# A graph attention layer and a routed feed-forward layer on one core: VectorE's queue in tiles 0 and 1, put in another order

## The chip, the cores and the metric

The kernel runs on one core of a Trainium2 chip. The metric is the device time of one execution in microseconds. Five engines work beside each other, each with its own queue that it works off strictly in order: TensorE (PE in the profile, its weight loads PEld), VectorE (DVE), ScalarE (ACT), GpSimd (POOL) and SyncE (SP), which here issues the DMAs. They wait for each other only on semaphores.

## The reference, cut to what matters

`x` is 1354 x 256 and `adj` a 0/1 matrix of 1354 x 1354. All is float32.

```python
inp = layernorm(x)
h = inp @ W;  Wh1 = h @ a[:256];  Wh2 = h @ a[256:]
e = leaky_relu(Wh1 + Wh2.T, 0.2)
attention = softmax(where(adj > 0, e, -1e12), axis=1)
negative  = -softmax(where(adj > 0, -e, -1e12), axis=1)
x = x + elu(concatenate([attention @ inp, negative @ inp], 1) @ wtrans)

flat = layernorm(x) * ln_scale + ln_bias
out_shared = swiglu(flat @ shared_in_w.T) @ shared_out_w.T + shared_out_b
# group by argmax of 2 logits, the top 2 of its 4 experts, weights comb, counts cnt
h_expert = swiglu(flat @ expert_in_w.T)
routed = cnt @ expert_out_bias + sum_e comb[:, e] * (h_expert @ expert_out_weight[e].T)
x = x + out_shared + routed
```

## The kernel before, in words

**Tiles.** The rows of the output are worked in 11 tiles (T = 11) of 124 rows. For each tile there is an attention part and, one tile later, a feed-forward part. The attention part of a tile goes over the 11 blocks of 128 columns in three units (UNITS: 4, 4 and 3 blocks). Matrix products are made in float16 with a high and a low part of each operand, so most tensors come with a second one that holds what the first rounded off: `v_hi` and `v_lo` (the values), `p_hi` and `p_lo` (the probabilities), `flat_hi` and `flat_lo`, `h_hi` and `h_lo`, and the weights.

**One tile's attention.** ScalarE makes the mask `madj` (`mask`). VectorE takes the row maxima of both signs (`prepare_max(t, 0)` and `prepare_max(t, 1)`, L935) and from them a shift per row (`prepare_shift`, five small instructions, L943 to L949, into `mcol`). TensorE transposes it (`mrow_part`), ScalarE copies it (`mrow_copy`), and TensorE adds shift and mask in PSUM (`shifts(t, u)`, L1295). VectorE adds ScalarE's `ramp` (`scores(t, u)`, L962, two instructions, one per sign). ScalarE takes the exponential and its high part (`exps` L667, `highs` L672), GpSimd subtracts for the low part (`lows`, L545), TensorE multiplies with the values (`attend`, L1307 and L1308 with the high part, L1312 with the low one). The three banks of `shifts` are shared: `shifts(t, u)` waits for all scores ahead of it. VectorE then ends the tile: `tail_start` (divide, L970 to L980), ScalarE's `elu_part` (L681), `tail_middle` (L985 to L991), GpSimd's `rstd` (L524), and `tail_end` (L997), which writes `y`.

**One tile's feed-forward part.** TensorE transposes `y` (`flat_transposes`, L1320), ScalarE scales it (`flat_part`, with `lnsb`), GpSimd makes its low part (`flat_low`). TensorE makes the gate's logits (`gate_logits`, L1326) and the two hidden layers (`hidden(t, 0)` shared, `hidden(t, 1)` experts, L1348). VectorE copies the logits out of PSUM (`gate_start`, L1006, which signals `gl_done`; `hidden(t, 1)` waits for it, since it writes that bank), works out the routing (`gate`, `gate_end`) and the activations (`swiglu`, L1050 and L1054). TensorE makes `counts`, `shared_out` and four `expert_pair`s; VectorE adds them up (`add_shared`, `add_pair`).

**The start.** Tiles 0 and 1 share their time with two things. One is the values: TensorE's `v_tile(j)` for 11 blocks, ScalarE's `v_high(j)` (L654) and VectorE's `v_low(j)` (L1149). A bank is used again after its `v_low`: `v_tile(7)` waits for `v_low(3)`, `v_tile(10)` for `v_low(6)` and for the mean of the rows (`mean`, L1156 to L1161), `mrow_part(1)` for `v_low(9)`, `attend(0, 2)` for `v_low(10)`. The other is the weights: 14 pieces of 512 KB go through 6 buffers of `stage`. ScalarE makes a high part (`weight_hi(n)`, L612), VectorE the low one (`weight_lo(n)`, L838); pieces 2, 3 and 5 are GpSimd's alone, and of pieces 10 and 12 ScalarE makes two passes (`weight_scaled`) and GpSimd the low part. Piece n is loaded when the low part of piece n - 6 is done. Pieces 1 to 4 are the weights of `hidden`, 5 that of `shared_out`, 6 to 13 those of the experts.

All orders are written out by hand. VectorE's is the list at L1163 to L1201, then its `first_tile` (L1084), then `tile(t)` for the rest. TensorE's `first_tile` is at L1417, ScalarE's list at L773 to L823, GpSimd's at L566 to L593, SP's loads at L424 to L440.

Of the kernel before, what the change touches and what calls it, by code (L numbers as in the profile page):

```python
# [23 lines left out]
ALU = mybir.AluOpType  # L24
# [21 lines left out]
def gnn_moe_kernel(nc, x, adj, gat_w, gat_a, wtrans, ln_pair, sh_in, sh_out, sh_out_b,  # L46
# [33 lines left out]
    with ExitStack() as ctx:  # L80
# [516 lines left out]
        def _(act):  # L597
# [11 lines left out]
            def weight_hi(n):  # L609
                src, hi, _ = weights[n]  # L610
                act.wait_ge(staged[n % STAGES], 16 * (n // STAGES + 1))
                nc.scalar.activation(flat_free(hi), stage[:, n % STAGES, :], ACT.Copy, scale=W_SCALE).then_inc(w_hi, 1)  # L612
# [39 lines left out]
            def v_high(j):  # L652
                act.wait_ge(v_mm, j + 1)
                nc.scalar.activation(v_hi[:, j, :, 0:C], v_ps[j].rearrange("p (s c) -> p s c", s=2), ACT.Copy,  # L654
                                     scale=V_SCALE / (X_SCALE * W_SCALE)).then_inc(vh_done, 1)
# [8 lines left out]
            def exps(t, u):  # L664
                act.wait_ge(z_done, 2 * (NU * t + u + 1))
                pr = scored(prob[:, u % 2], t, u)
                nc.scalar.activation(pr, pr, ACT.Exp).then_inc(exp_done, 1)  # L667
# [129 lines left out]
            highs(0, 1)  # L797
            v_high(7)
            v_high(8)
            exps(0, 2)  # L800
            highs(0, 2)
            v_high(9)
            v_high(10)
            ramps(1, 0, 4)
            mrow_copy(1)
            weight_hi(1)
            ramps(1, 4, 8)
            exps(1, 0)
            highs(1, 0)
# [17 lines left out]
        def _(dve):  # L827
# [7 lines left out]
            def weight_lo(n):  # L835
                _, hi, lo = weights[n]
                dve.wait_ge(w_hi, BY_ACT_DVE.index(n) + 1)
                nc.vector.scalar_tensor_tensor(out=flat_free(lo), in0=stage[:, n % STAGES, :], scalar=W_SCALE, in1=flat_free(hi),  # L838
                                               op0=ALU.mult, op1=ALU.subtract).then_inc(w_lo, 1)
# [85 lines left out]
            def prepare_start(t):  # L925

                prep.tile(t)
                dve.wait_ge(madj_ready, t + 1)
# [73 lines left out]
            def gate_start(t, logit_ps):  # L1002

                gates_c.tile(t)
                dve.wait_ge(logits, t + 1)
                nc.vector.scalar_tensor_tensor(out=gl[:, :], in0=logit_ps, scalar=1.0 / X_SCALE, in1=gate_bias[:, :],  # L1006
                                               op0=ALU.mult, op1=ALU.add).then_inc(gl_done, 1)

            def gate(t):

                dve.wait_ge(gl_done, t + 1)
                nc.vector.tensor_scalar(pen[:, 0:1], gl[:, 1:2], gl[:, 0:1], -BIG, ALU.is_gt, ALU.mult)
                gates_c.link(nc.vector.tensor_scalar(pen[:, 1:2], gl[:, 1:2], gl[:, 0:1], -BIG, ALU.is_le, ALU.mult))
                for g in range(G):
                    e = slice(g * EG, (g + 1) * EG)
                    ins = nc.vector.tensor_scalar(z8[:, e], gl[:, G + g * EG:G + (g + 1) * EG], pen[:, g:g + 1], None, ALU.add)
                gates_c.link(ins)
                nc.vector.tensor_reduce(route[:, 0:1], z8[:, :], AX_X, ALU.max, negate=True).then_inc(negmax, 1)

                z_j = z8[:, :].unsqueeze(1).broadcast_to((P, E, E))  # L1020
                z_i = z8[:, :].unsqueeze(2).broadcast_to((P, E, E))
                nc.vector.tensor_tensor(cmp_gt[:, :, :], z_j, z_i, ALU.is_gt)
                gates_c.link(nc.vector.tensor_tensor(cmp_eq[:, :, :], z_j, z_i, ALU.is_equal))
                gates_c.link(nc.vector.tensor_tensor(cmp_eq[:, :, :], cmp_eq[:, :, :], earlier[:, :, :], ALU.mult))
                gates_c.link(nc.vector.tensor_tensor(cmp_gt[:, :, :], cmp_gt[:, :, :], cmp_eq[:, :, :], ALU.add))
                gates_c.link(nc.vector.tensor_reduce(picked[:, :], cmp_gt[:, :, :], AX_X, ALU.add))
# [55 lines left out]
                                               in1=acc_o[:, :], op0=ALU.mult, op1=ALU.add).then_inc(pair_used, 1)  # L1082

            def first_tile():  # L1084
                gate_start(0, logit_ps)
                gate(0)
                weight_lo(8)
                swiglu(0, 0)
                gate_end(0)
                swiglu(0, 1)  # L1090
                weight_lo(9)
                weight_lo(11)
                weight_lo(13)
                prepare_start(2)
                prepare_max(2, 0)
                prepare_max(2, 1)
                prepare_shift(2)
                add_shared(0)
                tail_start(1)
                add_pair(0, 0)  # L1100
                tail_middle(1)
                add_pair(0, 1)
                tail_end(1)
                add_pair(0, 2)
# [65 lines left out]
                v_low(j)  # L1170
            row_sums(1, 0)
            scores(0, 0)
            mean()
            v_low(3)
            prepare_start(1)
            prepare_max(1, 0)
            scores(0, 1)
            for j in range(4, 7):
                v_low(j)
            prepare_max(1, 1)  # L1180
            v_low(7)
            scores(0, 2)
            prepare_shift(1)
            for j in range(8, T):
                v_low(j)
            scores(1, 0)
            tail_start(0)
            scores(1, 1)
            tail_middle(0)
            tail_end(0)  # L1190
            dve.wait_ge(small_in, 9 * 16)
            nc.vector.tensor_scalar(lnsb[:, :, :], lnsb[:, :, :], X_SCALE, None, ALU.mult).then_inc(ln_scaled, 1)
            weight_lo(1)
            weight_lo(4)
            scores(1, 2)
            weight_lo(6)
            dve.wait_ge(bias_done, 1)
            low = slice(LOW, 2 * LOW)
            nc.vector.scalar_tensor_tensor(out=bias_parts[low, :], in0=bias_rows[low, :], scalar=H_SCALE * W_SCALE / CNT_SCALE, in1=bias_parts[low, :],
                                           op0=ALU.mult, op1=ALU.subtract).then_inc(bias_done, 1)  # L1200
            weight_lo(7)  # L1201
            first_tile()
            for t in range(2, T - 2):
                tile(t, True)
# [6 lines left out]
        def _(pe):  # L1211
# [204 lines left out]

            def first_tile():  # L1417
                attend(1, 0)
                flat_transposes(0)
                shifts(1, 2)  # L1420
                attend(1, 1)
                pe.wait_ge(rows_done, 3)
                low_done(pe, 1)
                low_done(pe, 2)
                low_done(pe, 3)
                low_done(pe, 4)
                gate_logits(0, logit_ps)
                hidden(0, 0)
                hidden(0, 1)
                attend(1, 2)  # L1430
                counts(0)
                low_done(pe, 5)
                pe.wait_ge(bias_done, 2)
                shared_out(0)
                first_high(0, 6)
                pe.wait_ge(cnt_copied, 1)
                first_high(1, 6)
                first_h_low(0)
                first_h_low(1)
                first_weight_low(0, 6)  # L1440
                first_weight_low(1, 6)
                mrow_part(2)
                pe.wait_ge(so_used, 1)
                first_high(2, 10)
                first_h_low(2)
                first_weight_low(2, 10)
# [121 lines left out]
```

## Time and profile before

| what | value |
|---|---|
| three executions | 355.2, 355.86, 356.44 us |
| their median | 355.86 us |
| the profiled execution | 355.03 us |
| its span, first to last instruction | 353.3 us |
| granted TensorE clock, mean over the span | 0.989 |
| TensorE busy | 331.4 us, 94% |
| VectorE busy | 283.3 us, 80% |
| ScalarE busy | 209.3 us, 59% |
| GpSimd busy | 148.2 us, 42% |

Busy shares are means over the whole span. The start, up to about 96 us, has another limit than the rest, so the timelines of the engines are read by stretch. In a timeline the brackets at the end of a line give the idle time of that engine before the instruction and the engine and tile whose signal ended it. An instruction that is held up after it was issued shows no idle time but a longer duration.

### The profile page before, as it was taken

How to read it: one execution, taken by the hardware profiler on the slowest of the kernel's cores; microseconds unless marked ns; L12 is line 12 of the kernel's file. 1: busy time of each engine (PE TensorE's matmuls, PEld its weight loads, DVE VectorE, ACT ScalarE, POOL GpSimd, SP SyncE). 2: the span in 40 equal slices, each digit the busy share in tenths (PEclk: the TensorE clock that was granted, in tenths of full speed). 3: DMA queues.
4: the chain of work that ended last, by engine and by line, in shares of the span. 5: the costliest groups of instructions: out<-in, count | busy, mean ns of one | idle time of the engine just before them, and what ended most of it. 6: DMA issues, size and time to landing. Idle time of an engine off the chain costs nothing.

```text
span 353.3 us, 7643 instructions
## 1 busy us (share of the span) xinstructions
PE 331.4 (94%) x2931; PEld 233.0 (66%) x2932; DVE 283.3 (80%) x741; ACT 209.3 (59%) x394; POOL 148.2 (42%) x137
## 2 busy tenths in 40 slices
PE   7699788777799999999999999999999999999996
PEld 2264446673388588498497597597597597596663
DVE  4997896889979779779789789689689689675464
ACT  3589679779387287287286286386386385361130
POOL 6675653614356056056146145155155164162120
PEclk9999999989899999999999999999999999999999
DMA  7982940432002012012011011021020000000000
GB/s 220 297 255 81 238 117 2 141 98 77 0 16 78 0 22 74 0 24 71 0 36 59 0 49 46 1 62 33 0 73 16 0 16 2 0 19 2 4 12 13
DMA packets 10393, 19.90 MB, mean 56 GB/s; under 512 B 1973, under 2 KB 7333, under 8 KB 10357
## 3 DMA queue, kind: packets, MB, share of 16 engines
q1 hardware_dynamic: 10356, 19.41, 19.5%
q8 instruction: 23, 0.38, 0.5%
q14 instruction: 14, 0.11, 0.1%
HBM read 18.01 MB, written 1.39 MB: 55 GB/s over the span
## 4 chain that ended last, share of the span: by engine, by line
PE 75%; DVE 12%; ACT 6%; issue 3%; DMA 2%; POOL 1%; SPq 0%; DVEq 0%
PE psum L1348 15%; PE psum L1384 10%; PE psum L1385 10%; PE psum L1388 10%; PE psum L1312 6%; PE psum L1307 6%; PE psum L1308 6%; PE psum L1295 3%; DVE ew L838 2%; PE psum L1250 1%; ACT ramp L662 1%; DMA xall<-x 1%; PE psum L1366 1%; PE psum L1365 1%; PE psum L1369 1%
## 5 line engine op out<-in xcount | busy, mean ns | idle before, releaser
L545 POOL TENSOR_TENSOR work<-work 128x992 f16<-128x992 f32 (+3 forms) x33 | 72.6, 2201 | 45.8 <-ACT work L672 45.2
L1385 PE MATMUL psum<-ew,h_hi 128*128 128x512 f16 x164 | 62.1, 379 | 0.0
L1384 PE MATMUL psum<-ew,h_hi 128*128 128x512 f16 x164 | 62.1, 379 | 0.0
L1348 PE MATMUL psum<-flat_hi,in_hi 128*128 128x124 f16 (+1 forms) x352 | 59.5, 220 | 2.2 <-DVE gl L1006 2.2
L1348 PE MATMUL psum<-flat_hi,in_lo 128*128 128x124 f16 (+1 forms) x352 | 59.6, 220 | 0.0
L1348 PE MATMUL psum<-flat_lo,in_hi 128*128 128x124 f16 (+1 forms) x352 | 59.5, 220 | 0.0
L1307 PE MATMUL psum<-v_hi,work 128*128 128x257 f16 x242 | 54.8, 273 | 0.0
L1308 PE MATMUL psum<-v_lo,work 128*128 128x256 f16 x242 | 54.8, 273 | 0.0
L554 POOL TENSOR_TENSOR h_lo<-hid,h_hi 128x496 f16<-128x496 f32 (+1 forms) x22 | 30.7, 1395 | 36.5 <-ACT h_hi L701 36.5
L667 ACT ACTIVATE work<-work 128x992 f32<-128x992 f32 (+3 forms) x33 | 31.4, 951 | 21.8 <-DVE work L962 21.8
L1078 DVE SCALAR_TENSOR_TENSOR acc_o<-psum,comb,acc_o 128x256 f32<-128x256 f32 x43 | 20.8, 484 | 28.8 <-PE psum L1388 28.4
L1388 PE MATMUL psum<-ew,h_lo 128*128 128x512 f16 x164 | 42.1, 379 | 0.0
L962 DVE TENSOR_TENSOR work<-psum,ramp 128x496 f32<-128x496 f32 (+3 forms) x66 | 38.1, 618 | 4.4 <-PE psum L1295 4.0
L688 ACT ACTIVATE flat<-psum,lnsb 128x128 f32<-128x128 f32 x22 | 8.9, 453 | 50.9 <-PE psum L1320 50.9
L1348 PEld LDWEIGHTS psum<-flat_hi,in_hi 128*128 128x128 f16 x352 | 35.8, 102 | 2.5 <-issue 2.3
L662 ACT ACTIVATE ramp<-s_row,t_ramp 128x124 f32<-128x124 f32 (+1 forms) x121 | 36.3, 384 | 0.0
L935 DVE CUSTOM_DVE_ANT_0 ttr_out<-madj,t_row 128x1354 bf16<-128x1354 bf16 x22 | 35.9, 1630 | 0.0
L1348 PEld LDWEIGHTS psum<-flat_lo,in_hi 128*128 128x128 f16 x352 | 35.0, 99 | 0.2
L1348 PEld LDWEIGHTS psum<-flat_hi,in_lo 128*128 128x128 f16 x352 | 35.0, 99 | 0.0
L1312 PE MATMUL psum<-v_hi,work 128*128 128x257 f16 x242 | 32.1, 272 | 0.6 <-POOL work L545 0.6
L672 ACT ACTIVATE work<-work 128x992 f16<-128x992 f32 (+3 forms) x33 | 31.6, 956 | 1.0
L1388 PEld LDWEIGHTS psum<-ew,h_lo 128*128 128x128 f16 x164 | 16.0, 98 | 19.3
(196 smaller groups left out, 667.7 us busy)
## 6 DMA issues: line engine op xcount, KB each, us to landing
adj_sb<-adj SPq DMA_DIRECT2D x11, 592.4 KB
stage<-ex_out SPq DMA_DIRECT2D x8, 512.0 KB, 4.8
out<-acc_o SPq DMA_DIRECT2D x11, 112.0 KB
xall<-x SPq DMA_DIRECT2D x1, 1120.0 KB
xall<-x SPq DMA_DIRECT2D x2, 512.0 KB, 5.1
stage<-sh_in SPq DMA_DIRECT2D x2, 512.0 KB, 10.7
stage<-ex_in SPq DMA_DIRECT2D x2, 512.0 KB, 11.9
adj_sb<-adj SPq DMA_DIRECT2D x10, 63.5 KB
```

The costliest lines, as they stand in the source:

```text
L545: nc.gpsimd.tensor_tensor(scored(p_lo[:, u], t, u), scored(prob[:, u % 2], t, u), scored(p_hi[:, u], t, u), ALU.subtract).then_inc(plo_don ...
L662: nc.scalar.activation(ramp[:, j, 0:r], s_row[:, i], ACT.Relu, bias=t_ramp[:, j:j + 1], scale=1.0 - SLOPE).then_inc(ramp_ready, 1)
L672: nc.scalar.activation(scored(p_hi[:, u], t, u), scored(prob[:, u % 2], t, u), ACT.Copy).then_inc(phi_done, 1)
L935: prep.link(nc.vector.tensor_tensor_reduce(out=ttr_out[:, :], in0=madj[t % 2][:, 0:N], in1=t_row[:, 0:N], scale=1.0, scalar=-2 * BIG, op0= ...
L962: nc.vector.tensor_tensor(o3, q3, ramp[:, j0:j0 + n, 0:rows(t)], ALU.subtract if s else ALU.add).then_inc(z_done, 1)
L1307: mm(acc_ps[s][:, 0:VW], lhsT=p_hi[:, u, s, i], rhs=v_hi[:, j0 + j, s, 0:VW], start=(j0 + j == 0), stop=False)
L1308: mm(acc_ps[s][:, 0:C], lhsT=p_hi[:, u, s, i], rhs=v_lo[:, j0 + j, s, :], start=False, stop=False)
L1312: ins = mm(acc_ps[s][:, 0:VW], lhsT=p_lo[:, u, s, j * P:(j + 1) * P], rhs=v_hi[:, j0 + j, s, 0:VW], start=False, stop=(j0 + j == T - 1))
L1348: ins = mm(bank[:, c * P:c * P + rows(t)], lhsT=a[:, w, k, cols], rhs=b[:, k, 0:rows(t)], start=(n == 0), stop=(n == len(terms) - 1))
L1384: mm(bank, lhsT=h_hi[:, 1, k, :], rhs=ew[:, 0, k, cols], start=(k == 0), stop=False)
L1385: mm(bank, lhsT=h_hi[:, 1, k, :], rhs=ew[:, 1, k, cols], start=False, stop=False)
L1388: ins = mm(bank, lhsT=h_lo[:, 1, k, :], rhs=ew[:, 0, k, cols], start=False, stop=(k == KH - 1))
```

## The change

Nothing is added and nothing removed; instructions are moved within their queues.

On VectorE, `mean` and `prepare_max(1, 0)` go behind `scores(0, 1)` and `v_low(4)` to `v_low(6)`; `scores(0, 2)` goes ahead of `prepare_max(1, 1)`; `weight_lo(1)` goes from behind y to between `v_low(8)` and `v_low(9)`; the scaling of `lnsb` goes ahead of `scores(1, 0)`; `scores(1, 2)` goes ahead of `weight_lo(4)`, right behind `tail_end(0)`; the logits' copy `gate_start(0)` goes ahead of `weight_lo(6)`, the bias step and `weight_lo(7)`; and `weight_lo(7)` goes behind `gate(0)`. On ScalarE, `weight_hi(1)` goes from behind `mrow_copy(1)` to ahead of `exps(0, 2)`. On TensorE, `shifts(1, 2)` goes ahead of `flat_transposes(0)`, the logits go ahead of the waits for the weights' low parts, and `hidden(0, 0)` no longer waits for pieces 3 and 4.

```diff
@@ scalar
             v_high(8)
+            weight_hi(1)
             exps(0, 2)
             highs(0, 2)
             v_high(9)
             v_high(10)
             ramps(1, 0, 4)
             mrow_copy(1)
-            weight_hi(1)
             ramps(1, 4, 8)
@@ vector, first_tile
-                gate_start(0, logit_ps)
                 gate(0)
+                weight_lo(7)
                 weight_lo(8)
                 swiglu(0, 0)
@@ vector
             scores(0, 0)
-            mean()
             v_low(3)
-            prepare_start(1)
-            prepare_max(1, 0)
             scores(0, 1)
             for j in range(4, 7):
                 v_low(j)
+            mean()
+            prepare_start(1)
+            prepare_max(1, 0)
+            scores(0, 2)
+            v_low(7)
             prepare_max(1, 1)
-            v_low(7)
-            scores(0, 2)
             prepare_shift(1)
-            for j in range(8, T):
-                v_low(j)
+            v_low(8)
+            weight_lo(1)
+            v_low(9)
+            v_low(10)
+            dve.wait_ge(small_in, 9 * 16)
+            nc.vector.tensor_scalar(lnsb[:, :, :], lnsb[:, :, :], X_SCALE, None, ALU.mult).then_inc(ln_scaled, 1)
             scores(1, 0)
             tail_start(0)
             scores(1, 1)
             tail_middle(0)
             tail_end(0)
-            dve.wait_ge(small_in, 9 * 16)
-            nc.vector.tensor_scalar(lnsb[:, :, :], lnsb[:, :, :], X_SCALE, None, ALU.mult).then_inc(ln_scaled, 1)
-            weight_lo(1)
+            scores(1, 2)
             weight_lo(4)
-            scores(1, 2)
+            gate_start(0, logit_ps)
             weight_lo(6)
...
-            weight_lo(7)
             first_tile()
@@ tensor, first_tile
                 attend(1, 0)
+                shifts(1, 2)
                 flat_transposes(0)
-                shifts(1, 2)
                 attend(1, 1)
+                gate_logits(0, logit_ps)
                 pe.wait_ge(rows_done, 3)
                 low_done(pe, 1)
                 low_done(pe, 2)
+                hidden(0, 0)
                 low_done(pe, 3)
                 low_done(pe, 4)
-                gate_logits(0, logit_ps)
-                hidden(0, 0)
                 hidden(0, 1)
```

## Rows read from the trace of the kernel before

**Rows 1.** The page's first line.

```profile
span 353.3 us, 7643 instructions
```

**Rows 2.** Table of stretches: busy us (x instructions) per engine, clock, DMA share, GB/s.

```profile
96.00:200.00 104.00, 104.00 (x968) 77.19 (x968) 86.85 (x236) 63.64 (x124) 43.23 (x28) 1.00 0.11 32
```

**Rows 3.** TensorE's timeline: start, duration, line, operation [idle before, who ended it].

```profile
40.33 0.39 PE L1277 MATMUL psum<-wt_hi,inp_hi 128*128 128x512 f16 x1 [2.10 <-DVE v_lo L1149]
...
50.85 1.04 PE L1312 MATMUL psum<-v_hi,work 128*128 128x257 f16 x8
...
66.83 0.58 PE L1326 MATMUL psum<-gates,flat 128*128 128x10 f32 x4 [0.22 <-DVE in_lo L838]
...
72.18 0.21 PE L1348 MATMUL psum<-flat_hi,in_hi 128*128 128x124 f16 x1 [2.15 <-DVE gl L1006]
...
89.66 0.32 PE L1286 MATMUL psum<-ident_h,mcol 128*128 128x128 f16 x2 [2.62 <-DVE mcol L949]
...
95.83 0.44 PE L1320 MATMUL psum<-ident_f,tail_sb 128*128 128x128 f32 x2 [1.09 <-DVE tail_sb L997]
```

**Rows 4.** VectorE's timeline, 36 to 56 us.

```profile
37.41 1.65 DVE L1156 TENSOR_TENSOR row_mean<-row_sum 128x2 f32<-128x2 f32 x1
...
40.20 3.05 DVE L935 CUSTOM_DVE_ANT_0 ttr_out<-madj,t_row 128x1354 bf16<-128x1354 bf16 x1
...
43.29 1.25 DVE L962 TENSOR_TENSOR work<-psum,ramp 128x496 f32<-128x496 f32 x2
...
49.38 0.40 DVE L943 TENSOR_TENSOR stat<-stat,st_col 128x1 f32<-128x1 f32 x1
...
51.70 1.29 DVE L1149 SCALAR_TENSOR_TENSOR v_lo<-psum,v_hi 128x512 f16<-128x512 f32 x2 [0.60 <-ACT v_hi L654]
54.35 1.25 DVE L962 TENSOR_TENSOR work<-psum,ramp 128x496 f32<-128x496 f32 x2 [1.37 <-PE psum L1295]
```

**Rows 5.** VectorE's timeline, 61 to 76 us.

```profile
61.95 0.41 DVE L997 TENSOR_SCALAR tail_sb<-tail_sb,mv 128x256 f32<-128x256 f32 x1 [0.68 <-POOL mv L524]
...
62.34 4.23 DVE L838 SCALAR_TENSOR_TENSOR in_lo<-stage,in_hi 128x1024 f16<-128x1024 f32 x2
...
70.17 1.78 DVE L838 SCALAR_TENSOR_TENSOR ew<-stage,ew 128x1024 f16<-128x1024 f32 x1 [1.11 <-ACT ew L612]
...
74.07 1.23 DVE L838 SCALAR_TENSOR_TENSOR ew<-stage,ew 128x1024 f16<-128x1024 f32 x1
75.96 0.67 DVE L1050 SCALAR_TENSOR_TENSOR gact<-gact,psum 128x496 f32<-128x496 f32 x1 [0.67 <-ACT gact L695]
```

**Rows 6.** GpSimd's timeline, 39 to 71 us.

```profile
39.75 2.07 POOL L545 TENSOR_TENSOR work<-work 128x992 f16<-128x992 f32 x1 [0.70 <-ACT work L672]
46.75 3.02 POOL L545 TENSOR_TENSOR work<-work 128x992 f16<-128x992 f32 x1 [4.92 <-ACT work L672]
...
62.44 3.06 POOL L545 TENSOR_TENSOR work<-work 128x992 f16<-128x992 f32 x1 [0.53 <-DVE tail_sb L997]
...
69.27 1.60 POOL L545 TENSOR_TENSOR work<-work 128x744 f16<-128x744 f32 x1 [2.17 <-ACT work L672]
```

**Rows 7.** ScalarE's timeline, 53 to 60 us.

```profile
53.46 1.05 ACT L612 ACTIVATE in_hi<-stage 128x1024 f16<-128x1024 f32 x1
...
55.64 1.03 ACT L667 ACTIVATE work<-work 128x992 f32<-128x992 f32 x1
...
59.46 0.40 ACT L681 ACTIVATE tail_sb<-tail_sb 128x256 f32<-128x256 f32 x1
```

**Rows 8.** Table of stretches as in rows 2: two with a lower clock.

```profile
72.70:76.10 3.40, 3.40 (x37) 3.40 (x35) 2.56 (x9) 3.04 (x6) 0.00 (x0) 0.50 0.50 159
...
89.80:93.20 3.40, 3.39 (x10) 1.19 (x9) 3.22 (x9) 0.99 (x3) 2.01 (x1) 0.50 0.00 0
```

**Rows 9.** DMA issues by line: KB each, median us from issue to landing.

```profile
stage<-ex_out SPq DMA_DIRECT2D x8, 512.0 KB, 4.8
...
stage<-ex_in SPq DMA_DIRECT2D x2, 512.0 KB, 11.9
```

## The prediction

> **What bounds the kernel now.** I read the page's first line [rows 1], then the table of stretches, then each engine's timeline between 36 and 96 us. The stretch behind 96 us [rows 2] shows TensorE busy 104.00 of 104.00 us at a granted clock of 1.00: from there on the kernel is bound by TensorE, no instruction there is touched, and the end moves one for one with the moment that stretch begins. TensorE's timeline [rows 3] tells which moment that is: the transposes at 95.83 us, for which it sat idle 1.09 us until VectorE wrote y of tile 1. Ahead of it TensorE idles in three large gaps (2.10, 2.15 and 2.62 us), each ended by VectorE: VectorE's queue between 36 and 95 us sets the end. All that the change can win is idle or blocked time of VectorE in that queue; its work stays the same.
>
> **Where VectorE loses time.** Two kinds. First, waits: 1.37 us before the first scores of tile 1 and 1.11 us for ScalarE's copy of weight 7 [rows 4, 5]. Second, blocking: the maximum that started at 40.20 took 3.05 us; GpSimd's subtraction ran from 39.75 to 41.82 [rows 4, 6], and 41.82 plus 1.43 is just where the maximum ended. So VectorE stood until GpSimd was done. The small addition at 49.38 (0.40 us) ended with GpSimd's 46.75 + 3.02 = 49.77 too, and the mean's first step took 1.65 us for two numbers per partition. The pair of weight low parts at 62.34 took 4.23 us: one of 1.1, then a stand until GpSimd's 62.44 + 3.06 = 65.50, then 1.1 [rows 5, 6]. It works the other way too: GpSimd's 3.06 us are 2.05 of its own and 1.0 in which VectorE was first. Reads from PSUM (the scores, the low parts of v) met GpSimd without any loss.
>
> The Trainium skill, SBUF — State Buffer, section Who interferes with whom, has this as an exclusive lock: a VectorE instruction with two inputs in SBUF and a GpSimd instruction that reads SBUF don't run together, and whichever issues first holds the port for all its time. The trace agrees, with the 3.05 and 3.06 us above. Were the port free for both, the sum below would be 5.4 instead of 3.0 us. The rule speaks against this change in one place: the shift of tile 1 and weight 1's low part come to stand beside GpSimd's third subtraction of tile 0.
>
> **The front: from 36 us to y of tile 0.** Edits that pull work forward: scores(0,1) no longer stand behind the mean and a maximum. Their shifts are ready about 38.3, so they run 38.3 to 39.5 where they ran at 43.29 [rows 4]: 5.0 earlier. The mean waits for GpSimd until 41.82 and ends about 42.3; the first maximum of tile 1 ends 43.9; scores(0,2) 44.9, v_low(7) 45.5. The second maximum meets GpSimd's second subtraction (asked for at 43.6, held by the first maximum, run 43.8 to 45.9) and ends 47.3. ScalarE's part: v_high(8) follows TensorE's v_tile(8) and ends 45.1; the moved copy of weight 1 (1.05 us [rows 7], its row at 53.46) costs its full time here, since exps(0,2) could have run at 45.1 and now runs at 46.05; the high part ends 47.7. GpSimd asks for its third subtraction (1.6 us, as at 69.27 [rows 6]) at 47.8. VectorE's five small steps of prepare_shift(1) would run 47.35 to 48.2, so the last two meet it. This is a draw within 0.05 us. I take the stand, as with the addition at 49.38: shift done 49.6, v_low(8) 50.2, weight 1's low part 51.3, v_low(9) 51.95 (0.61 us each [rows 4]). Who waits for that: TensorE's mrow_part(1), queued ahead of shifts(1,0), attend(0,2) and everything behind. It ran at 52.44 right behind v_low(9) (51.70 + 1.29 for two, the first done 52.4) and now runs at 52.0. So nearly 5 us pulled forward shrink to 0.4, because the third subtraction and weight 1's low part now stand ahead of v_low(9).
>
> ScalarE adds a little: its mrow_copy no longer waits behind ramps and the 1.05 us of weight 1 is gone from between the ramps, so exps(1,0) wait for scores(1,0) alone. Those start at 53.55 (54.35 before) and end 54.8, and exps(1,0) start at 54.85 for 55.64 [rows 4, 7]. From there ScalarE's queue up to elu_part(0) at 59.46 [rows 7] is unchanged and full. So y of tile 0, at 61.95 [rows 5], comes 0.8 earlier.
>
> Against that stands TensorE's clock. attend(0,1) ended at 51.89 [rows 3] and now ends about 49.7, for v_tile(8) no longer waits for the late scores(0,1). TensorE then has nothing until 52.0: a new gap of 2.3 us, a transpose, and 0.5 us more. The gap of 2.15 was followed by a stretch at clock 0.50, the lower of the two levels, 1.2 GHz; the one of 2.62 also [rows 3, 8]; the one of 2.10 by none. At half clock the 18 matmuls of attend(0,2) take 3.9 instead of 2.0 us, tail_start(0) follows at 57.0 and scores(1,1) behind it; y then comes 0.2 to 0.4 later than now. Ends of the front: 0.8 earlier, 0.3 later. The rows nearest in length differ, so I take a value between, **0.3 earlier**.
>
> **Behind y of tile 0.** Before, from y (61.95) to swiglu(0,0) (75.96) there are 14.0 us [rows 5]. After, counted from y's start:
> scores(1,2) from 0.3 to 1.2 (its shifts are now ahead of the transposes; TensorE has them by then). Weight 4's low part stands until GpSimd's subtraction, which starts 0.5 behind y and takes 2.05, is done at 2.55, and ends 3.65. The logits: TensorE's attend(1,1) ends 0.9 behind that subtraction, at 3.5, the gate matmuls take 0.6 [rows 3], so VectorE waits to 4.1 and has them copied at 4.25. Queued behind that new wait are weight 6's low part and all of the gate; its price is 0.45. Weight 6 to 5.35. The bias step then stands for GpSimd's last subtraction (asked for at 4.75, run 5.3 to 6.85) and ends 7.15. The gate 2.0 (71.95 to 74.07, less the copy), to 9.15. Weights 7 and 8, 1.1 each, to 11.3. ScalarE has the tanh ready at 11.0: route_exp at 8.0, weight 10's two passes 2.05, tanh 0.55. So 11.3 us for 14.0, a **gain of 2.7**: the stand of 2.0 for the first pair of weights becomes 1.3, the idle 1.11 and the blocked 0.6 at 70.17 go, weight 1's 1.1 has left the stretch, idle 0.67 before 75.96 goes; against it 0.45 for the logits and 1.5 at the bias step.
>
> hidden(0,1), which waited 2.15 us for the logits' copy [rows 3], starts at once. TensorE then runs dry before the counts, for about 2.2 us. Even if its clock falls there, shared_out and two expert pairs are at most 1.7 us later, and its gap of 2.62 behind them [rows 3] covers that; without this cover it would cost the 1.7. From swiglu(0,0) on all three queues are as before, with the same blocking, down to y of tile 1.
>
> Loads: on SP's queue weights 7, 10, 12, 13 wait for low parts 1, 4, 6, 7. Load 7 goes 13 us earlier, 10 and 12 about 3; load 13 leaves at about the old time less 0.5, while weight_hi(13) wants it 3 us sooner. At the median of 4.8 us [rows 9] it still lands 1 to 2 us ahead.
>
> **Sum.** 0.3 + 2.7 = 3.0 us off the profiled execution's 355.0 gives 352.0; that execution lies 0.8 below the median 355.86, so for the median I say **352.9**.
>
> **Rivals.** (a) The five small steps of prepare_shift(1) slip through ahead of GpSimd: only weight 1 stands, for 0.6; mrow_part(1) at 51.2, the gap before it 1.5 us and no fall of the clock, y 1.7 earlier. 355.86 - 1.7 - 2.7 = 351.4. For it: the draw; against it: GpSimd took the port at once in all rows.
> (b) GpSimd loses the port at y: if its lows(1,1) start after weight 4's low part instead of ahead of it, attend(1,1) and the logits come 1.8 later and VectorE stands in gate_start; gain 1.2, 354.7. For it: gate_start is now a wait in the middle of the queue; against: GpSimd is 0.7 us ahead.
> (c) No gain: swiglu(0,0) is early but TensorE's work before 95.83 becomes the bound. It would need more than the 1.09 + 2.62 us of idle [rows 3]; two half-clock stretches cost 3.4. About 355.9.
> (d) Slower: load 13 lands late. It decides once landing takes longer than about 6 us, as then ScalarE stands before mask(2) and VectorE before tile 2's maxima; the input weights took 11.9 us [rows 9]. That gives 355.86 - 3.0 + 5.9 = 358.8; slower than before from 9 us on. Against it: the loads of that stretch share the queue with nothing but each other.
>
> **Chances.** Forecast 0.53 (its own range 352.0 to 353.7), (a) 0.25, (b) 0.11, (c) 0.07, (d) 0.04. The range 350.8 to 354.7 takes in (a) less 0.6 for the scatter of the runs, and (b). About 0.3%, 1.1 us, is what a measurement can tell: faster 0.88, within 0.07, slower 0.05.
>
> **What would show it.** Right: scores(0,1) near 38.3; TensorE idle over 2 us before mrow_part(1) near 52.0; a maximum and the bias step lengthened by GpSimd; VectorE idle under 0.6 before the logits' copy; swiglu(0,0) 11.3 us behind y; y of tile 1 at 92.4. Wrong: the shift's small steps unblocked (then a), logits over 1 us late (b), TensorE no longer idle before tile 1's transposes (c), ScalarE idle before weight 13 (d).

## The result, and the profile after

The changed kernel takes 353.24 us (median of 5 executions, 352.96 to 354.53) for 355.20 (355.02 to 356.44): 1.96 us less, a ratio of 0.9948 with a 95% interval of 0.9931 to 0.9965. I had said 2.9 to 3.0 less. The direction was right, and a third of the gain is missing. A second set of the same kernel, `after_again` below, came out smaller by its median: 0.9 us less.

The profiled execution after: 352.96 us, span 351.2. VectorE's timeline, the lines that answer to [rows 4] and [rows 5]:

```profile
36.05 1.26 DVE L962 TENSOR_TENSOR work<-psum,ramp 128x496 f32<-128x496 f32 x2 [2.62 <-PE psum L1296]
...
38.14 1.25 DVE L962 TENSOR_TENSOR work<-psum,ramp 128x496 f32<-128x496 f32 x2 [0.24 <-PE psum L1296]
...
41.21 0.45 DVE L1156 TENSOR_TENSOR row_mean<-row_sum 128x2 f32<-128x2 f32 x1
...
45.31 1.80 DVE L935 CUSTOM_DVE_ANT_0 ttr_out<-madj,t_row 128x1354 bf16<-128x1354 bf16 x1
...
47.62 1.59 DVE L947 SCALAR_TENSOR_TENSOR stat<-stat,slope_s,signs 128x2 f32<-128x2 f32 x1
...
53.29 1.26 DVE L962 TENSOR_TENSOR work<-psum,ramp 128x496 f32<-128x496 f32 x2 [0.88 <-PE psum L1296]
...
60.88 0.41 DVE L997 TENSOR_SCALAR tail_sb<-tail_sb,mv 128x256 f32<-128x256 f32 x1 [0.68 <-POOL mv L524]
...
62.11 2.42 DVE L838 SCALAR_TENSOR_TENSOR in_lo<-stage,in_hi 128x1024 f16<-128x1024 f32 x1
64.95 0.17 DVE L1006 SCALAR_TENSOR_TENSOR gl<-psum,gate_bias 128x10 f32<-128x10 f32 x1 [0.42 <-PE psum L1327]
65.03 1.22 DVE L838 SCALAR_TENSOR_TENSOR ew<-stage,ew 128x1024 f16<-128x1024 f32 x1
66.28 1.71 DVE L1201 SCALAR_TENSOR_TENSOR bias_parts<-bias_rows,bias_parts 32x256 f16<-32x256 f32 x1
...
72.30 0.67 DVE L1050 SCALAR_TENSOR_TENSOR gact<-gact,psum 128x496 f32<-128x496 f32 x1
...
91.71 0.40 DVE L997 TENSOR_SCALAR tail_sb<-tail_sb,mv 128x256 f32<-128x256 f32 x1
```

And two lines of the kernel before that [rows 4] and [rows 5] don't have, the first scores of tile 0 and y of tile 1:

```profile
36.24 1.26 DVE L962 TENSOR_TENSOR work<-psum,ramp 128x496 f32<-128x496 f32 x2 [2.62 <-PE psum L1295]
...
95.37 0.40 DVE L997 TENSOR_SCALAR tail_sb<-tail_sb,mv 128x256 f32<-128x256 f32 x1
```

The second scores stand at 38.14 for 43.29. Five instructions are stretched by GpSimd: the mean (0.45 us for its first step, which takes 0.15 alone), the second maximum (1.80 for 1.57), the fourth small step of the shift (1.59 for 0.22), weight 4's low part (2.42 for 1.22) and the bias step (1.71 for 0.42). y of tile 0 is at 60.88 for 61.95, swiglu(0,0) at 72.30 for 75.96, and y of tile 1 at 91.71 for 95.37, 3.66 earlier. Yet the span is only 2.1 shorter. GpSimd's timeline shows who held the port:

```profile
43.37 2.32 POOL L545 TENSOR_TENSOR work<-work 128x992 f16<-128x992 f32 x1 [1.74 <-ACT work L672]
47.58 1.60 POOL L545 TENSOR_TENSOR work<-work 128x744 f16<-128x744 f32 x1 [1.90 <-ACT work L672]
...
65.58 2.13 POOL L545 TENSOR_TENSOR work<-work 128x744 f16<-128x744 f32 x1 [0.52 <-ACT work L672]
```

The third subtraction was issued at 47.58 and the shift's step at 47.62: the draw that I had put within 0.05 us. TensorE's timeline, for [rows 3]:

```profile
51.79 0.29 PE L1287 MATMUL psum<-ident_h,mcol 128*128 128x128 f16 x2 [2.21 <-DVE v_lo L1149]
...
73.82 0.22 PE L1355 MATMUL psum<-ident_h,cnt 128*128 128x128 f16 x1 [1.27 <-DVE cnt L1031]
75.11 0.37 PE L1366 MATMUL psum<-so_hi,h_hi 128*128 128x256 f16 x1 [1.06 <-ACT cnt_t L709]
...
85.99 0.28 PE L1287 MATMUL psum<-ident_h,mcol 128*128 128x128 f16 x2 [2.52 <-DVE mcol L949]
86.31 1.04 PE L1399 MATMUL psum<-ew,h_hi 128*128 128x512 f16 x4
...
92.17 0.69 PE L1321 MATMUL psum<-ident_f,tail_sb 128*128 128x128 f32 x2 [2.67 <-DVE tail_sb L997]
92.65 0.63 PE L1385 MATMUL psum<-ew,h_hi 128*128 128x512 f16 x1
93.08 0.63 PE L1386 MATMUL psum<-ew,h_hi 128*128 128x512 f16 x1
```

The table of stretches after, for [rows 8]:

```profile
75.10:78.50 3.40, 3.39 (x15) 2.17 (x16) 3.37 (x4) 2.44 (x4) 3.40 (x3) 0.51 0.01 2
88.70:92.10 3.40, 0.80 (x6) 0.39 (x4) 3.22 (x11) 0.04 (x1) 0.56 (x1) 0.99 0.00 0
92.10:95.50 3.40, 3.33 (x9) 1.48 (x10) 2.05 (x5) 2.47 (x5) 0.67 (x1) 0.50 0.02 5
```

Here the rest of the gain went. Before, a stretch at clock 0.50 lay at 89.8 to 93.2, ahead of y of tile 1, in work that was waiting for y anyway. After, that work (from 86.31 on) runs at full clock, TensorE is done early, its gap before the transposes grows from 1.09 to 2.67 us, and the stretch at half clock comes at 92.1, in the part that TensorE bounds. Its matmuls start 0.43 us apart (92.65, 93.08); the same ones in the kernel before start about 0.22 apart (96.11, 96.32, 96.54).

One table helps with all that follows. It divides a profiled execution at four starts: the first scores of tile 0 (L962), y of tile 0 (L997), swiglu(0,0) (L1050), y of tile 1 (L997). All numbers are differences of rows; the last column goes up to the end of the span.

| kernel | first scores at | to y of tile 0 | to swiglu(0,0) | to y of tile 1 | to the end |
|---|---|---|---|---|---|
| before | 36.24 | 25.71 | 14.01 | 19.41 | 257.9 |
| after | 36.05 | 24.83 | 11.42 | 19.41 | 259.5 |

0.19 + 0.88 + 2.59 - 1.6 gives the 2.1 us of the span.

### The profile page after: what moved, and what is told of

Same layout as the page of the kernel before. It is cut to its first block, busy times and chain, and to the rows that moved or that the text cites. A ratio compares the mean times of both kernels' runs of the same rounds, so it can differ in the third digit from the quotient of the medians.

```text
span 351.2 us, 7644 instructions
## 1 busy us (share of the span) xinstructions
PE 332.8 (95%) x2932; PEld 233.5 (66%) x2932; DVE 281.7 (80%) x741; ACT 209.1 (60%) x394; POOL 146.5 (42%) x137
## 3 DMA queue, kind: packets, MB, share of 16 engines
q1 hardware_dynamic: 10356, 19.41, 19.8%
## 4 chain that ended last, share of the span: by engine, by line
PE 79%; DVE 10%; ACT 4%; issue 3%; POOL 1%; DMA 1%; SPq 0%; DVEq 0%
PE psum L1349 15%; PE psum L1385 10%; PE psum L1386 10%; PE psum L1389 10%; PE psum L1313 7%; PE psum L1308 6%; PE psum L1309 6%; PE psum L1296 3%; DVE ew L838 2%; PE psum L1251 1%; PE psum L1218 1%; PE psum L1367 1%; PE psum L1366 1%; PE psum L1370 1%; DMA xall<-x 1%
## 5 line engine op out<-in xcount | busy, mean ns | idle before, releaser
L545 POOL TENSOR_TENSOR work<-work 128x992 f16<-128x992 f32 (+3 forms) x33 | 71.5, 2166 | 45.2 <-ACT work L672 44.7
L1385 PE MATMUL psum<-ew,h_hi 128*128 128x512 f16 x164 | 63.0, 384 | 0.0
L1386 PE MATMUL psum<-ew,h_hi 128*128 128x512 f16 x164 | 62.9, 384 | 0.0
L1349 PE MATMUL psum<-flat_hi,in_hi 128*128 128x124 f16 (+1 forms) x352 | 57.9, 217 | 0.3 <-POOL flat_lo L549 0.3
L1349 PE MATMUL psum<-flat_hi,in_lo 128*128 128x124 f16 (+1 forms) x352 | 57.9, 217 | 0.0
L1349 PE MATMUL psum<-flat_lo,in_hi 128*128 128x124 f16 (+1 forms) x352 | 57.9, 217 | 0.0
L962 DVE TENSOR_TENSOR work<-psum,ramp 128x496 f32<-128x496 f32 (+3 forms) x66 | 38.1, 618 | 4.2 <-PE psum L1296 3.7
L935 DVE CUSTOM_DVE_ANT_0 ttr_out<-madj,t_row 128x1354 bf16<-128x1354 bf16 x22 | 34.6, 1574 | 0.0
```

The source lines that it names most:

```text
L545: nc.gpsimd.tensor_tensor(scored(p_lo[:, u], t, u), scored(prob[:, u % 2], t, u), scored(p_hi[:, u], t, u), ALU.subtract).then_inc(plo_don ...
L935: prep.link(nc.vector.tensor_tensor_reduce(out=ttr_out[:, :], in0=madj[t % 2][:, 0:N], in1=t_row[:, 0:N], scale=1.0, scalar=-2 * BIG, op0= ...
L962: nc.vector.tensor_tensor(o3, q3, ramp[:, j0:j0 + n, 0:rows(t)], ALU.subtract if s else ALU.add).then_inc(z_done, 1)
L1349: ins = mm(bank[:, c * P:c * P + rows(t)], lhsT=a[:, w, k, cols], rhs=b[:, k, 0:rows(t)], start=(n == 0), stop=(n == len(terms) - 1))
L1385: mm(bank, lhsT=h_hi[:, 1, k, :], rhs=ew[:, 0, k, cols], start=(k == 0), stop=False)
L1386: mm(bank, lhsT=h_hi[:, 1, k, :], rhs=ew[:, 1, k, cols], start=False, stop=False)
```

## The experiments

The medians of 4 to 12 executions are set beside the kernel before on the same chip (355.1 to 355.2); `bias_early` and `v_first` are one execution each. The executions of one kernel scatter by up to 5 us, so each kernel's profile is divided as above. The start scatters by itself, in work that all versions share: in the five profiles in which the clock falls at 25 to 26 us, the first scores come at 37.6 to 38.4 us, in eight others at 36.0 to 36.5, and in `fill_y`, with half clock from 12.1 to 18.9 us, at 37.3. One such fall blurs a difference of 2 us between two executions.

### Is the clock behind y the cause: filling TensorE's gaps

`fill_y` and `fill_y4` put ten and four matmuls on constant data into the gap before the transposes of y, `fill_shift` puts ten into the one before the transposes of tile 2's shift.

```diff
@@ fill_y, tensor, tile (fill_y4: keep_busy(4))
                 shifts(t, 0)
+                if t == 2:
+                    keep_busy(10)
                 flat_transposes(f)
@@ fill_shift, tensor, first_tile
+                keep_busy(10)
                 mrow_part(2)
```

> The changed kernel with ten matmuls on constant data (0.216 us each at full clock) in TensorE's gap of 2.67 us before the transposes of tile 1's y. Theory, clock: that gap brings the stretch at clock 0.50 that begins at 92.1 us and costs 1.7 us in the part that TensorE bounds; filled, the stretch goes and the time is 353.2 - 1.7 = 351.5 us. Rival, the clock has nothing to do with the missing gain and another wait in tile 2 takes it: 353.2 or, where the matmuls delay the transposes, up to 0.3 more.

> The changed kernel with the same ten matmuls, but in the earlier gap of 2.52 us, before the transposes of tile 2's shift. Theory, the gap right before the transposes of y brings the fall: the stretch at 92.1 us stays, 353.2 us. Rival, the earlier gap of 2.52 us brings it: 351.5 us.

`fill_y`: 354.23 us (351.15 to 356.04), ratio 0.9966 (0.9937 to 0.9994): not the 351.5 of the theory, and above the rival's 353.2 to 353.5 too. `fill_shift`: 353.53, ratio 0.9954 (0.9927 to 0.9980). TensorE's timeline and two stretches of `fill_y`, then a stretch of `fill_shift`:

```profile
92.26 1.89 PE L1415 MATMUL psum<-ew,h_hi 128*128 128x512 f16 x4
93.96 0.60 PE L1296 MATMUL psum<-mrow,madj 128*128 128x248 f16 x4
94.41 2.32 PE L1218 MATMUL psum<-fill 128*128 128x512 bf16 x10
96.56 0.38 PE L1321 MATMUL psum<-ident_f,tail_sb 128*128 128x128 f32 x2
```

```profile
53.00:56.40 3.40, 2.88 (x14) 1.92 (x15) 1.92 (x4) 1.58 (x6) 0.00 (x0) 0.50 0.43 154
90.60:94.00 3.40, 3.40 (x10) 1.20 (x9) 3.22 (x9) 0.42 (x1) 0.92 (x1) 0.50 0.00 0
```

```profile
92.00:95.40 3.40, 3.16 (x9) 1.42 (x10) 2.23 (x5) 2.30 (x5) 0.67 (x1) 0.50 0.02 5
```

`fill_shift` rules out its rival: with its earlier gap down to 0.45 us the clock falls at 92.0 all the same, and the end comes 259.4 behind y of tile 1. `fill_y` failed as a cure: in its profile the clock fell before the gap, TensorE came late, and ten matmuls held the transposes back (96.56, where y, from 95.09, was ready at 95.5); 258.9 to the end. The transposes start 1.47 us behind y's start there and 0.46 in the changed kernel; less those 1.0 us it is 257.9, the number of the kernels without half clock behind y. And it showed a second place: a stretch at half clock from 53.0, and 26.95 us to y of tile 0 for 24.83.

With `after_again` beside it, `fill_y4` was the better attempt:

> The changed kernel once more, beside the others of this set. Theory: y of tile 1 stands 3.5 us earlier than before, and in the executions in which the clock falls behind it 1.6 are lost; the median lies at 353.2 us, 2.0 below the kernel before. Rival: the 353.2 of five executions was low by chance, and the median comes within 1.0 of the kernel before.

> The changed kernel with four matmuls on constant data (0.9 us) instead of ten in TensorE's gap ahead of the transposes of tile 1's y; the gap is 1.8 us then. Ten delayed the transposes by about 1 us where TensorE came late. Theory, clock: the shorter gap brings no fall behind y, the end comes 257.9 us behind y's start instead of 259.5, and the median is 351.7 us. Rival, 1.8 us of idle time beside 2.5 us ahead of the shift's transposes still bring the fall: 259.4 behind y, 353.2 us.

`after_again` has 354.20 us (351.39 to 355.13, 12 executions), ratio 0.9953 (0.9933 to 0.9972). By its ratio it agrees with the first set. By its median it lies 0.9 below the kernel before and not 2.0, which is where the rival put it. So the gain is about 0.5%, somewhere between 1 and 2 us, and the 353.24 of five executions was on the low side. Its profile has 24.82, 11.42, 19.41 and 259.4, clock 0.50 from 94.0: the pieces repeat to 0.2 us or better. `fill_y4` has 353.10 (351.27 to 355.71), ratio 0.9936 (0.9911 to 0.9962), 257.9 to the end, and 26.94 to y of tile 0. Five of its 12 executions lie under 352, one of `after_again`'s does; but `front_only` below, with nothing filled, has three. And in its profile the clock had fallen at 91.0 already, so that the gap was short without the four matmuls: this profile can't show that they keep the clock up, and the medians' intervals overlap. That filling helps is not shown.

### Which part carries the gain: the front alone, the back alone

`front_only` is the kernel before with the moves up to `scores(1, 0)`, those of weight 1 and `lnsb` among them. `back_only` is the kernel before with the others.

```diff
@@ front_only, vector, behind tail_end(0): as before, without weight 1 and lnsb
             tail_end(0)
             weight_lo(4)
             scores(1, 2)
             weight_lo(6)
...
             weight_lo(7)
@@ back_only, vector: the front as before, then
             weight_lo(1)
+            scores(1, 2)
             weight_lo(4)
-            scores(1, 2)
+            gate_start(0, logit_ps)
             weight_lo(6)
...
-            weight_lo(7)
```

> The kernel before with the changes up to the first scores of tile 1 alone (with weight 1's parts and the scaling moved forward); everything behind y of tile 0 as before. Worked from rows: y of tile 0 comes 0.9 us earlier as in the changed kernel, and since weight 1's low part (1.1 us) and the stand of 1.0 behind it have left the stretch behind y, swiglu(0,0) comes about 11.3 us behind y, no later than in the changed kernel. Then y of tile 1 is 3.5 us earlier and the clock takes 1.7 back: 353.2 to 353.6 us. Rival, the changes behind y (scores, logits' copy, weight 7) are what shortens it, and moving weight 1 gives its 1.1 us alone: y of tile 1 is 2.0 earlier, 353.2 to 354.9 us.

> The kernel before with the changes behind y of tile 0 alone: weight 1's parts, the mean and the maxima stay where they were. Worked from rows: y of tile 0 as before, swiglu(0,0) 12.0 us behind it for 14.0, so y of tile 1 is 2.0 us earlier. If TensorE's clock then falls in the part that it bounds, 1.7 of that are lost: 354.9 us; if not, 353.2 us. Rival, these edits carry the whole of the 2.7 us: y of tile 1 is 2.7 earlier, 352.5 to 354.2 us.

| kernel | median us | ratio (95%) | first scores at | to y of tile 0 | to swiglu(0,0) | to y of tile 1 | to the end |
|---|---|---|---|---|---|---|---|
| front_only | 353.59 | 0.9957 (0.9931 to 0.9984) | 36.09 | 26.41 | 11.92 | 19.43 | 257.9 |
| back_only | 353.09 | 0.9938 (0.9918 to 0.9958) | 37.88 | 22.82 | 12.56 | 19.42 | 257.9 |

Of the 2.59 us between y and swiglu(0,0), the front's moves alone bring 2.1: weight 1's low part left the stretch, and with it one stand. The back's moves alone bring 1.45. They overlap, since both shorten one queue with the same stands in it. Neither has the stretch at half clock behind y of tile 1, and both end 257.9 behind it, like the kernel before. So by their medians either half alone (1.6 and 2.1 us less than before) takes off as much as the whole change; only the pieces tell them apart. Both medians came out near the expected numbers partly by luck: `front_only` has 11.92 for the 11.3 said, no half clock behind y where one was expected, and a longer front; `back_only` has 12.56 for the 12.0 said, and a shorter front. The 26.41 of `front_only` to y of tile 0 are again a fall in the front, the table of stretches of `front_only`:

```profile
53.80:57.20 3.40, 3.40 (x18) 2.34 (x16) 1.56 (x6) 2.58 (x5) 0.44 (x1) 0.50 0.07 28
```

`back_only`'s 22.82 are luck: its first scores came 1.6 late, and the mean's first step (0.15 us) and the first maximum (1.57) then missed GpSimd, which had cost 1.5 us each [rows 4].

### The price of weight 1 in the front, and one more way to use the gap

`w1_late` moves weight 1's low part behind the last low part of v; `pair_first` moves a real expert pair into the gap before y; `both` does both.

```diff
@@ w1_late, vector
-            weight_lo(1)
             v_low(9)
             v_low(10)
+            weight_lo(1)
@@ pair_first, tensor, tile
+                if t == 2:
+                    pe.wait_ge(mrow_ready, t + 1)
+                    expert_pair(f - 1, 3)
                 flat_transposes(f)
-                pe.wait_ge(mrow_ready, t + 1)
-                expert_pair(f - 1, 3)
+                if t != 2:
+                    pe.wait_ge(mrow_ready, t + 1)
+                    expert_pair(f - 1, 3)
```

> The changed kernel with weight 1's low part behind v_low(10) instead of ahead of v_low(9). Theory: the 1.1 us stand on the path to the transposes of tile 1's shift; they run 1.1 earlier, TensorE's gap of 2.2 us ahead of them shrinks to 1.1, the first scores of tile 1 start 0.9 earlier and so does y of tile 0: 352.3 us. Rival, another wait ends last (ramps, v_high) and y stays: 353.2 us.

> The changed kernel with the last expert pair of tile 0 (12 matmuls, 2.6 us at full clock) ahead of the transposes of tile 1's y in tile 2, where TensorE idles 2.67 us, instead of behind them. Theory, clock: the stretch at clock 0.50 behind y costs 1.7 us there because real work runs in it; with the pair in the gap TensorE is busy up to y, the work behind it is short, and hidden(1,0) starts about 2.4 us earlier than in the changed kernel: 353.2 - 2.4 = 350.8 us. Rival, TensorE then waits for the first scores of tile 2 and for flat's low part as long as it saved, and the clock falls in that gap: 353.2 us, or up to 0.5 more.

> The changed kernel with both: weight 1's low part behind v_low(10), and the last expert pair of tile 0 ahead of the transposes of tile 1's y. Theory: the two gains add, 353.2 - 2.4 - 0.9 = 349.9 us. Rival: only one of them holds, 350.8 to 352.3 us.

| kernel | median us | ratio (95%) | first scores at | to y of tile 0 | to swiglu(0,0) | to y of tile 1 | to the end |
|---|---|---|---|---|---|---|---|
| w1_late | 351.08 | 0.9892 (0.9859 to 0.9925) | 36.53 | 23.78 | 11.43 | 19.41 | 257.9 |
| pair_first | 354.46 | 0.9975 (0.9947 to 1.0004) | 36.06 | 24.82 | 11.43 | 19.40 | 259.3 |
| both | 351.70 | 0.9916 (0.9890 to 0.9943) | 37.67 | 23.77 | 11.44 | 19.41 | 259.4 |

`w1_late` gives 1.05 us up to y of tile 0 for the 0.9 expected, so the 1.1 us of weight 1 did stand on the path. TensorE's timeline and two stretches of `w1_late`:

```profile
51.15 0.28 PE L1287 MATMUL psum<-ident_h,mcol 128*128 128x128 f16 x2 [1.07 <-DVE v_lo L1149]
...
91.61 0.44 PE L1321 MATMUL psum<-ident_f,tail_sb 128*128 128x128 f32 x2 [1.30 <-DVE tail_sb L997]
```

```profile
85.10:88.50 3.40, 3.06 (x9) 1.17 (x10) 3.23 (x10) 1.46 (x5) 2.13 (x1) 0.51 0.00 0
91.60:95.00 3.40, 3.39 (x20) 1.94 (x20) 2.25 (x5) 2.53 (x5) 0.67 (x1) 1.00 0.00 0
```

The fall at 85.1 is the covered one: work at half clock there shrinks the gap before y to 1.30 us, and behind y the clock is full. Its five executions lie within 350.18 to 351.92. The median is 2.2 us below the changed kernel's 353.24 (3.1 below that of `after_again`) where 0.9 was expected: 1.05 is the path, and the rest fits the place of the fall (257.9 for 259.5), which the edit was not made for. That the fall stays there in every execution isn't shown. `pair_first` missed its 350.8 and lies above its rival's range (up to 353.7) too. TensorE's timeline shows why:

```profile
86.32 1.89 PE L1399 MATMUL psum<-ew,h_hi 128*128 128x512 f16 x4
...
93.30 0.38 PE L1321 MATMUL psum<-ident_f,tail_sb 128*128 128x128 f32 x2
94.34 0.58 PE L1296 MATMUL psum<-mrow,madj 128*128 128x248 f16 x4 [0.65 <-DVE work L962]
...
105.37 0.23 PE L1355 MATMUL psum<-ident_h,cnt 128*128 128x128 f16 x1 [1.26 <-DVE cnt L1031]
```

The clock fell at 85.7, the pair ran late and held the transposes back to 93.30, where y was there at 92.1. Waits of 0.65, 0.51 and 1.26 us follow, the last for VectorE's counts of tile 1: even an earlier start meets VectorE in tile 2. `both` loses its second gain in the same way: it lands in its rival's range.

### One port for two engines

`bias_early` moves the bias step ahead of the logits' copy; `v_first` moves two low parts of v, which read PSUM, ahead of the small steps of the shift.

```diff
@@ bias_early, vector
+            dve.wait_ge(bias_done, 1)
+            nc.vector.scalar_tensor_tensor(out=bias_parts[low, :], ...
             gate_start(0, logit_ps)
             weight_lo(6)
-            dve.wait_ge(bias_done, 1)
-            nc.vector.scalar_tensor_tensor(out=bias_parts[low, :], ...
@@ v_first, vector
+            v_low(8)
+            v_low(9)
             prepare_shift(1)
-            v_low(8)
             weight_lo(1)
-            v_low(9)
             v_low(10)
```

> The changed kernel with the bias step ahead of the logits' copy. In the changed kernel it took 1.71 us for 0.42, until GpSimd's last subtraction of tile 1 ended. Theory, one port for both: the bias step takes 0.42, the stand goes to the next VectorE instruction with SBUF operands that GpSimd meets (weight 6's low part or the gate), and swiglu(0,0) follows y of tile 0 as before, within 0.3 us of 11.4. Rival, the bias step is slow by itself there (it waits for ScalarE's bias_high or for the write to 32 partitions): it takes 1.7 us again, and nothing behind it is longer.

> The changed kernel with v_low(8) and v_low(9), which read PSUM, ahead of the five small steps of prepare_shift(1), and weight 1's low part behind those. Theory, one port: the two low parts run beside GpSimd's third subtraction at their 0.6 us each, the shift's first step then waits for its end (1 us or less instead of 1.4), the transposes of the shift run about 1.6 us earlier counted from the first scores, and y of tile 0 comes 23.6 us behind them instead of 24.8. Rival, any VectorE instruction is slowed beside GpSimd: v_low(8) or v_low(9) takes over 1.2 us and y stays at 24.8.

`bias_early`: 350.88 us (one execution); VectorE's timeline, with GpSimd's last subtraction issued at 65.54:

```profile
64.54 0.77 DVE L1199 SCALAR_TENSOR_TENSOR bias_parts<-bias_rows,bias_parts 32x256 f16<-32x256 f32 x1
65.34 0.17 DVE L1006 SCALAR_TENSOR_TENSOR gl<-psum,gate_bias 128x10 f32<-128x10 f32 x1
...
66.56 0.21 DVE L1012 TENSOR_SCALAR pen<-gl 128x1 f32<-128x1 f32 x1
66.69 0.20 DVE L1013 TENSOR_SCALAR pen<-gl 128x1 f32<-128x1 f32 x1
66.93 1.34 DVE L1016 TENSOR_SCALAR z<-gl,pen 128x4 f32<-128x4 f32 x2
```

The stand left the bias step and went to the gate's third step (1.34 us; 0.36 in the changed kernel). The bias step still took 0.77 us, 0.35 more than the 0.42 of the kernel before; it met an earlier and shorter subtraction of GpSimd (63.98 to 65.04). So the stand belongs to the meeting with GpSimd and not to the instruction. swiglu(0,0) comes 10.97 behind y for 11.42, a little more than the 0.3 expected at most: 0.42 of that is the wait for the logits, now covered. Its 257.9 to the end come with a fall at 85.4, the covered place.

`v_first`: 354.31 us (one execution), VectorE's timeline:

```profile
48.70 0.69 DVE L1149 SCALAR_TENSOR_TENSOR v_lo<-psum,v_hi 128x512 f16<-128x512 f32 x1
49.56 0.69 DVE L1149 SCALAR_TENSOR_TENSOR v_lo<-psum,v_hi 128x512 f16<-128x512 f32 x1 [0.17 <-ACT v_hi L654]
50.17 0.57 DVE L943 TENSOR_TENSOR stat<-stat,st_col 128x1 f32<-128x1 f32 x1
...
56.74 2.11 DVE L976 TENSOR_SCALAR tail_sb<-tail_sb 128x256 f32<-128x256 f32 x1
```

GpSimd's third subtraction ran from 49.12 to 50.72, and the second low part took its 0.69 us within it. The shift's first step waited 0.4. The transposes of the shift came 14.0 us behind the first scores for 15.7. But y of tile 0 stayed at 24.74, where 23.6 was expected: now a step of the tail met GpSimd's next subtraction and took 2.11 us for 0.29. What was won in one place was paid in the next.

### The version that beats both

```diff
@@ best, vector
+            v_low(8)
+            v_low(9)
             prepare_shift(1)
-            v_low(8)
-            weight_lo(1)
-            v_low(9)
             v_low(10)
+            weight_lo(1)
@@ and the bias step as in bias_early
```

> The changed kernel with three moves on VectorE: v_low(8) and v_low(9) ahead of prepare_shift(1), weight 1's low part behind v_low(10), the bias step ahead of the logits' copy. Theory: y of tile 0 1.2 us earlier than in the changed kernel counted from the first scores, 0.4 less between y and swiglu(0,0); 353.2 - 1.6 = 351.6 us where the clock falls behind y of tile 1 all the same, 350.1 where it falls ahead of it. Rival, the moves don't add: 351.1 us, as with weight 1 moved alone.

349.84 us (349.10 to 350.71, 4 executions), ratio 0.9849 with an interval of 0.9824 to 0.9874; 23.09, 10.98, 19.41 and 257.9. The first two terms are 2.2 us less than in the changed kernel, where 1.6 was expected: 1.74 instead of 1.2 up to y. The step of the tail that had met GpSimd in `v_first` was issued 0.35 us ahead of GpSimd's subtraction here and took 0.29 us; VectorE's timeline, then GpSimd's:

```profile
54.66 0.29 DVE L976 TENSOR_SCALAR tail_sb<-tail_sb 128x256 f32<-128x256 f32 x1
```

```profile
55.01 2.22 POOL L545 TENSOR_TENSOR work<-work 128x992 f16<-128x992 f32 x1 [5.91 <-ACT work L672]
```

In this profile no fall came around y of tile 1, neither ahead of it nor behind it, though the gap there was 2.68 us. The table of stretches of `best`:

```profile
86.50:89.90 3.40, 0.74 (x6) 0.33 (x4) 3.22 (x11) 0.00 (x0) 0.56 (x1) 1.00 0.00 0
89.90:93.30 3.40, 3.38 (x20) 1.93 (x20) 2.24 (x5) 2.52 (x5) 0.67 (x1) 1.00 0.02 5
```

So the gap's length alone doesn't decide whether the clock falls, and one profile doesn't show that the edits keep the fall away.

## Why the prediction was right or wrong

**The bound.** TensorE is busy without a gap behind y of tile 1, before and after. That the end moves one for one with y of tile 1 was the step that failed: y came 3.66 us earlier, the end 2.1. The missing 1.6 are the half-clock stretch behind y in the table of stretches, and the profiles in which nothing in TensorE's queue held the transposes of y back agree on it: 259.4 to 259.5 us from y to the end in the four that have one there (the changed kernel twice, `fill_shift`, `v_first`), 257.9 in the seven that have none (before, `fill_y4`, `front_only`, `back_only`, `w1_late`, `bias_early`, `best`). The other three have no such stretch behind y, but transposes that were held back: `fill_y` 258.9, `pair_first` 259.3, `both` 259.4. I had the number, "two half-clock stretches cost 3.4" in rival (c), and priced a fall after the counts as covered by the gap of 2.62 us; that was right (clock 0.51 at 75.1, and 19.41 us from swiglu to y as before). What I missed is that the earlier kernel's second fall was covered too, and that without it TensorE waits longer (2.67 us for 1.09) before the one place where nothing covers. I had put this fall at nothing.

**The front.** In the profile 0.88 us up to y, with the shift's step held as chosen, the gap of 2.2 us (2.3 said) and the transposes at 51.79 (52.0 said). The value of 0.3 was a compromise between no fall of the clock (0.8) and a fall (-0.3), so it could not be met by either; that 0.6 more came than said was luck, and it hides a part of the 1.6 that were missed. Both happen: no fall in the changed kernel's two profiles, a fall at 53 to 54 in `fill_y`, `fill_y4` and `front_only`, at 1.6 to 2.1 us (26.41 and 26.95 for 24.83) instead of the 1.1 that I had. The size of that term was too small: beside the slow matmuls of attend(0,2), a step of the tail can then meet GpSimd's subtraction (1.74 us at L976 in `fill_y4`).

**Behind y of tile 0.** 2.59 us for 2.7 said, 11.42 for 11.3; the logits' wait 0.42 for 0.45, the bias step held to 1.71. This part held by its timeline, step by step: weight 4's low part ended 3.65 behind y (3.65 said), weight 6's 5.37 (5.35), the bias step 7.11 (7.15). The list of reasons beside it doesn't add up to the 2.7, though: 0.7 + 1.11 + 0.6 + 1.1 + 0.67 less 0.45 and 1.5 are 2.2, so it leaves 0.5 of the gain unnamed.

**The lock.** As the Trainium skill, SBUF — State Buffer, section Who interferes with whom, says, issue order decides; `bias_early` and `v_first` show it here: the stand went from the bias step to the gate's third step and from the shift's step to the tail's, and the low part of v, which reads PSUM, passed. That a stand always moves on is not so: in `best` it was missed by 0.35 us. The 5.4 us that the sum was said to be with a free port no run shows.

**The rivals.** weight_hi(13) ran at 77.39 without a wait: rival (d) did not come. Nor did (a), the small steps slipping through, nor (b), late logits, nor (c): TensorE was idle 2.67 us before the transposes of y, so its work ahead of them was no bound. What came, a half-clock stretch behind them, was in none of the four.

**The sum.** 0.3 + 2.7 = 3.0 said; 0.2 of an earlier start, 0.9 and 2.6 less 1.6 measured, 2.1 in all. The 0.2 are chance, since nothing ahead of the first scores was changed. The 353.24 lies in the forecast's own range of 352.0 to 353.7; the 354.20 of `after_again` lies above it and within the wider one, up to 354.7.

## What to carry to other kernels

When an engine's early part is made faster, ask what its slow spots were hiding: a half-clock stretch in work that waits anyway is free, and the same stretch 2.3 us later (92.1 for 89.8) cost 1.6 us. Beside a GpSimd instruction that reads SBUF, put VectorE instructions that read PSUM; moving one with two SBUF inputs elsewhere can just hand its stand to the next, as in `bias_early` and `v_first`, so look at what comes behind it. Where executions scatter by more than the effect, divide the profile at a few fixed starts and compare the pieces.

## What the runs showed of the hardware that I had not expected

A gap of 2.67 or 2.68 us of TensorE ahead of the transposes of y was followed by a half-clock stretch in four profiles (the changed kernel twice, `fill_shift`, `v_first`), and one of 2.68 us in `best` was not. A fall in TensorE's work just ahead of y makes that gap shorter (0.98 to 1.30 us in the kernel before, `front_only`, `back_only`, `w1_late` and `bias_early`), and in no profile with such a fall did another come right behind y. What decides where the clock falls stays open. Falls at 25 to 26 us, in work that all versions share, come with first scores 1.1 to 2.4 us later; together with the lock, a shift of 1.6 us at the start even made a later stretch shorter (22.82 us for 25.71). Beside a running subtraction of GpSimd, two VectorE instructions on one element per partition ran at once (0.21 and 0.20 us at 66.56 and 66.69 in `bias_early`), and the next, on four, waited.
